# Where the expert biases enter the PSUM banks: by matmuls of a selected row, or by copies of rows broadcast in DMA

## The diff under test

The biases of each tile's expert are loaded from DRAM, broadcast to all 128 partitions, by two transfers a tile on SyncE's queue (128x1024 and 128x256 in fp32). ScalarE copies them into the two gate and value banks and into the output bank ahead of the products, which all accumulate with start=False. The bias matmuls, `sel`, and the preparation of bf16 parts in the routing stage are gone. Twenty small matmuls with start=True open the six banks once.

```diff
                                                 sem("e_shift_ready"))
         e_w_first = nc.alloc_semaphore("e_first_experts_loaded")
         e_ld = [nc.alloc_semaphore(f"e_rows_loaded{n}") for n in range(U)]
+        e_bgl = [nc.alloc_semaphore(f"e_gate_value_bias_loaded{n}") for n in range(2)]
+        e_bol = [nc.alloc_semaphore(f"e_out_bias_loaded{n}") for n in range(U // 2)]
+
+        def bias_load(sp, j, u):
+            e = sp.value_load(expert_reg[0:1, bass.ds(j, 1)], min_val=0, max_val=EXP - 1)
+            row = bias_in[bass.ds(e, 1), :]
+            sp.dma_start(bias_gv[u % 2][:, :], row[:, 0:2 * FF].to_broadcast([P, 2 * FF])).then_inc(e_bgl[u % 2], 16)
+            sp.dma_start(bias_o[u % (U // 2)][:, :], row[:, 2 * FF:].to_broadcast([P, D])).then_inc(e_bol[u % (U // 2)], 16)
         r_iota, r_wg = sem("r_iotas"), sem("r_gate_loaded")
         r_vd, r_rd, r_nb, r_xt = sem("r_variances"), sem("r_roots"), sem("r_shifts"), sem("r_normalized")
         r_t, r_tc, r_g = sem("r_transposed"), sem("r_copied"), sem("r_gate_product")
@@ -996,13 +1001,7 @@
             sp.wait_ge(c_wo, 2 * NBLK)
             for e in range(FIRST):
                 sp.dma_start(experts[:, e, :].bitcast(fp32), expert_w[:, e * EW:(e + 1) * EW]).then_inc(e_w_first, 16)
-            sp.dma_start(rowc[:, :], rowc_in).then_inc(e_rowc, 16)
             store(NBLK - 2)
-            sp.wait_ge(e_zero, 1)
-            for g, (col, width) in enumerate(BIAS):
-                for n in range(PARTS):
-                    at = STRIP * g + n * EXP
-                    sp.dma_start(bias_f[at:at + EXP, 0:width], bias_in[:, col:col + width]).then_inc(e_bias, 16)
             sp.wait_ge(e_fill, 1)
             sp.dma_start(routed[EXP * REGION:, :], fill[:, :]).then_inc(e_filled, 16)
...
@@ -1019,6 +1018,8 @@
             for u in range(U):
                 row = sp.value_load(row_reg[0:1, u:u + 1], min_val=0, max_val=EXP * REGION)
                 sp.dma_start(rows4[u][:, :], routed[bass.ds(row, P), :]).then_inc(e_ld[u], 16)
+            for u in range(2):
+                bias_load(sp, u, u)
             sp.wait_ge(c_st, 16 * NBLK)
             sp.wait_ge(e_shs, 16)
 
...
@@ -1648,18 +1648,6 @@
                 nc.vector.memset(ones8[:, :], 1.0)
                 cp(tile_no[:, :], tile_no_i[:, :])
                 early.link(ts(tile_row[:, :], tile_no_i[:, :], float(P), None, MUL))
-
-            def expert_bias():
-                dve.wait_ge(e_rowc, 16)
-                dve.wait_ge(e_bias, 16 * PARTS * len(BIAS))
-                early.link(cp(row_expert[:, :], rowc[:, 0:1].broadcast_to([P, P])))
-                for n in range(PARTS):
-                    early.link(cp(bias_p[:, :], bias_f[:, :]))
-                    if n == 0:
-                        early.link(ts(biases[:, :], bias_p[:, :], rowc[:, 1:2], None, MUL))
-                    else:
-                        early.link(stt(biases[:, :], bias_p[:, :], rowc[:, 1 + n:2 + n], biases[:, :], MUL, ADD))
-                    early.link(tt(bias_f[:, :], bias_f[:, :], bias_p[:, :], SUB))
 
...
                 if i == NBLK - 1:
                     expert_prep()
-                if i == NBLK:
-                    expert_bias()
                 if following:
                     scan_products(i + 1, 1)
                     scan_sums(i + 1, 1)
...
         padding = sb("padding", [P, U])
...
@@ -1854,9 +1840,19 @@
                 row = sp.value_load(row_reg[0:1, bass.ds(j, 1)], min_val=0, max_val=EXP * REGION)
                 sp.dma_start(rows4[u][:, :], routed[bass.ds(row, P), :]).then_inc(e_ld[u], 16)
 
+            for u in range(2, U):
+                sp.wait_ge(e_pregv, u - 1)
+                if u >= U // 2:
+                    sp.wait_ge(e_prey, u - U // 2 + 1)
+                bias_load(sp, u, u)
             with sp.Fori(1, N_TILES // U) as i:
                 for u in range(U):
+                    sp.wait_ge(e_pregv, i * U + u - 1)
+                    sp.sem_inc(e_sp_on)
+                    sp.wait_ge(e_prey, i * U + u - U // 2 + 1)
+                    sp.sem_inc(e_sp_on)
                     load(i * U + u, u)
+                    bias_load(sp, i * U + u, u)
             for u in range(U):
                 sp.wait_ge(e_sc[u], 16 * (N_TILES // U))
 
@@ -1906,32 +1902,21 @@
                     last = nc.tensor.transpose(b_x[:, c * P:(c + 1) * P], rows4[u % U][:, c * P:(c + 1) * P], ident[:, :])
                 last.then_inc(e_t, 1)
 
-            def bias_rows(g, dst, u):
-
-                strip = slice(STRIP * g, STRIP * (g + 1))
-                mm(dst, sel[u % U][strip, :], biases[strip, 0:BIAS[g][1]], start=True, stop=False)
-
-            def gate_value(j, u, out_j=None, out_u=0):
+            def gate_value(j, u):
 
                 e = pe.value_load(expert_reg[0:1, bass.ds(j, 1)], min_val=0, max_val=EXP - 1)
 
                 pe.wait_ge(e_w_rest, pe.value_load(need_reg[0:1, bass.ds(j, 1)], min_val=1, max_val=1 + 16 * (EXP - FIRST)))
                 pe.wait_ge(e_xs, j + 1)
-                pe.wait_ge(e_sel, j + 1)
-                if not (isinstance(j, int) and j < 2):
-                    pe.wait_ge(e_hid, j - 1)
-                bias_rows(0, b_gv[u % 2][0][:, :], u)
-                bias_rows(1, b_gv[u % 2][1][:, :], u)
-                if out_j is not None:
-                    out_bias(out_j, out_u)
+                pe.wait_ge(e_pregv, j + 1)
                 hi, lo, bf = xT[u % 2]
                 for n, done in enumerate((e_g, e_v)):
                     dst = b_gv[u % 2][n]
                     for c in range(DC):
                         w, w_low = weights(e, n * HI + c * FF, FF)
-                        mm(dst[:, :], hi[:, c, :], w, start=False, stop=False)
-                        mm(dst[:, :], lo[:, c, :], w, start=False, stop=False)
-                        last = mm(dst[:, :], bf[:, c, :], w_low, start=False, stop=c == DC - 1)
+                        mm(dst[:, :], hi[:, c, :], w, start=False, stop=False, skip_group_check=True)
+                        mm(dst[:, :], lo[:, c, :], w, start=False, stop=False, skip_group_check=True)
+                        last = mm(dst[:, :], bf[:, c, :], w_low, start=False, stop=c == DC - 1, skip_group_check=True)
                     last.then_inc(done, 1)
 
             def hidden_back(j, u):
@@ -1942,31 +1927,24 @@
                     last = nc.tensor.transpose(b_h[:, c * P:(c + 1) * P], hid[:, c * P:(c + 1) * P], ident[:, :])
                 last.then_inc(e_th, 1)
 
-            def out_bias(j, u):
-                if not (isinstance(j, int) and j < 2):
-                    pe.wait_ge(e_ye, j - 1)
-                bias_rows(2, b_y[u % 2][:, 0:D], u)
-
             def out_rows(j, u):
                 e = pe.value_load(expert_reg[0:1, bass.ds(j, 1)], min_val=0, max_val=EXP - 1)
                 pe.wait_ge(e_hs, j + 1)
+                pe.wait_ge(e_prey, j + 1)
                 hi, lo, bf = hT4[u % 2]
                 dst = b_y[u % 2][:, 0:D]
                 for c in range(FC):
                     w, w_low = weights(e, 2 * HI + c * D, D)
-                    mm(dst, hi[:, c, :], w, start=False, stop=False)
-                    mm(dst, lo[:, c, :], w, start=False, stop=False)
-                    last = mm(dst, bf[:, c, :], w_low, start=False, stop=c == FC - 1)
+                    mm(dst, hi[:, c, :], w, start=False, stop=False, skip_group_check=True)
+                    mm(dst, lo[:, c, :], w, start=False, stop=False, skip_group_check=True)
+                    last = mm(dst, bf[:, c, :], w_low, start=False, stop=c == FC - 1, skip_group_check=True)
                 last.then_inc(e_y, 1)
 
             def step(j, u, turn):
 
                 known = isinstance(j, int)
-                out_j, out_u = (j - 1, u - 1 if u else U - 1) if not known or j >= 1 else (None, 0)
                 if not known or j + 1 < N_TILES:
-                    gate_value(j + 1, u + 1, out_j, out_u)
-                else:
-                    out_bias(out_j, out_u)
+                    gate_value(j + 1, u + 1)
                 if not known or j + 2 < N_TILES:
                     rows_in(j + 2, u + 2, turn + (u + 2) // U)
                 if not known or j < N_TILES:
@@ -1974,6 +1952,10 @@
                 if not known or j >= 1:
                     out_rows(j - 1, u - 1 if u else U - 1)
 
+            for dst in (*b_gv[0], *b_gv[1], b_y[0][:, 0:D], b_y[1][:, 0:D]):
+                for c in range(dst.shape[1] // P):
+                    last = mm(dst[:, c * P:(c + 1) * P], ones_bf[:, :], ones_bf[:, :], start=c == 0, stop=False, skip_group_check=True)
+            last.then_inc(e_open, 1)
             rows_in(0, 0, 0)
             rows_in(1, 1, 0)
             pe.wait_ge(e_w_first, 16 * FIRST)
@@ -2010,21 +1992,44 @@
                     act.wait_ge(e_sc[u % U], turn * 16)
                 fn(y4[u % U][:, :], b_y[u % 2][:, 0:D], ACT.Copy, scale=weight4[:, u % U:u % U + 1]).then_inc(e_ye, 1)
 
+            def bias_gate_value(j, u, turn):
```

(43 more changed lines are left out.)

## What the kernel has to compute

```python
B, S, H, DFF, E, K = (2, 512, 256, 512, 8, 2)
xt = x.reshape(-1, H)                      # 4096 tokens
topv, topi = jax.lax.top_k(xt @ Wg.T, K)
w = jax.nn.softmax(topv, axis=-1)
comb = jnp.einsum('tke,tk->te', jax.nn.one_hot(topi, E, dtype=x.dtype), w)
g = jnp.einsum('th,efh->etf', xt, W1) + b1[:, None, :]
v = jnp.einsum('th,efh->etf', xt, W2) + b2[:, None, :]
h = jax.nn.silu(g) * v
eo = jnp.einsum('etf,ehf->eth', h, W3) + b3[:, None, :]
out = jnp.einsum('eth,te->th', eo, comb)
```

## The kernel as it stood

| | before |
|---|---|
| time, median of 3 runs (lowest to highest) | 1833.79 us (1831.24 to 1834.64) |
| the profiled execution: its own time, its span | 1834.22 us, 1832.5 us |
| PE busy | 1558.1 us (85%) |
| DVE busy | 1238.0 us (68%) |
| ACT busy | 834.1 us (46%) |
| POOL busy | 446.4 us (24%) |
| mean granted TensorE clock | 0.925 |
| experts<-expert_weights on ScalarE's queue | 6 transfers of 2304.0 KB, 21.9 us to landing |
| rows<-routed_rows on SyncE's queue | 72 transfers of 130.0 KB, 2.0 us to landing |

### Profiler output for the unedited kernel

One profiled execution on the slowest core, in us unless ns is written; L12 is line 12 of the kernel. 1 busy time (PEld: TensorE's weight loads), 2 busy tenths in 40 slices (PEclk: granted clock), 3 DMA queues, 4 the chain that ended last, 5 costly groups with the idle time before them and its releaser, 6 DMA issues. The chain is left out here.

```text
span 1832.5 us, 26761 instructions
## 1 busy us (share of the span) xinstructions
PE 1558.1 (85%) x8341; PEld 1247.7 (68%) x8378; DVE 1238.0 (68%) x3030; ACT 834.1 (46%) x1324; POOL 446.4 (24%) x387
## 2 busy tenths in 40 slices
PE   2599999999999999994699999996619999999960
PEld 2487878787887878773588887786616666666640
DVE  7656666566657566446788999998335666666648
ACT  4444445353444445314466686665513333333323
POOL 0110202020111111112244555555521111111123
PEclk7699999999999999997799999998859999999995
DMA  7110303020202111113000101113257111111127
GB/s 290 35 52 1 101 9 99 12 86 24 78 32 72 38 58 52 47 53 132 0 24 6 39 28 46 36 35 137 86 182 308 51 49 49 49 46 49 43 100 291
DMA packets 69252, 134.00 MB, mean 73 GB/s; under 512 B 9144, under 2 KB 46320, under 8 KB 65952
## 3 DMA queue, kind: packets, MB, share of 16 engines
q1 hardware_dynamic: 61760, 100.59, 16.2%
q0 software_dynamic: 6528, 17.97, 2.7%
q10 hardware_dynamic: 864, 14.16, 1.8%
HBM read 77.79 MB, written 54.89 MB: 72 GB/s over the span
## 5 line engine op out<-in xcount | busy, mean ns | idle before, releaser
L345 POOL CAST piece_hi<-piece 128x512 fp32r<-128x512 f32 x48 | 37.3, 778 | 616.4 <-DMA piece<-in_m_dram 616.4
L562 ACT ACTIVATE f<-bank,vecs 128x512 f32<-128x512 f32 x128 | 87.4, 689 | 216.0 <-PE bank L404 210.8
L1932 PE MATMUL bank<-experts,xT_hi 128*128 x288 | 162.7, 565 | 0.0
L1880 POOL DMA_INDIRECT expert_rows<-y,dest_i x72 | 68.7, 955 | 350.4 <-ACT y L2011 350.4
L404 PE MATMUL bank<-yt_hi,w 128*128 128x512 f32 x256 | 113.7, 444 | 41.9 <-DVE f L706 26.7
L1994 ACT ACTIVATE xT_hi<-bank 128x256 fp32r<-128x256 f32 x72 | 27.6, 384 | 214.5 <-PE bank L1906 185.4
L1933 PE MATMUL bank<-experts,xT_lo 128*128 x288 | 114.1, 396 | 0.0
L404 PE MATMUL bank<-yt_lo,w 128*128 128x512 f32 x256 | 111.1, 434 | 0.0
L1062 POOL TENSOR_TENSOR k_lo<-kg,k_hi 128x512 fp32r<-128x512 f32 x64 | 90.1, 1408 | 83.9 <-ACT kg L1323 83.2
L2054 DVE CAST xT_bf<-bank 128x256 bf16<-128x256 f32 x72 | 30.5, 424 | 115.0 <-ACT xT_hi L1994 115.0
L1957 PE MATMUL bank<-experts,hTe_hi 128*128 x288 | 104.1, 363 | 0.2
(11 more groups left out here) (415 smaller groups left out, 4922.2 us busy)
## 6 DMA issues: line engine op xcount, KB each, us to landing
experts<-expert_weights ACTq DMA_DIRECT2D x6, 2304.0 KB, 21.9
piece<-in_m_dram SPq DMA_DIRECT2D x48, 256.0 KB
expert_weights<-piece_hi SPq DMA_DIRECT2D x48, 256.0 KB, 2.0
rows<-routed_rows SPq DMA_DIRECT2D x72, 130.0 KB, 2.0
fy<-expert_rows SPq DMA_DIRECT2D x8, 1024.0 KB, 14.4
expert_weights<-piece_lo SPq DMA_DIRECT2D x48, 128.0 KB, 2.0
routed_rows<-fill SPq DMA_DIRECT2D x41, 130.0 KB, 2.4
experts<-expert_weights SPq DMA_DIRECT2D x2, 2304.0 KB, 12.0
```

The lines of the kernel that those rows point to most:

```text
L345: nc.gpsimd.tensor_copy(piece_hi[:, :], piece[:, :]).then_inc(w_hi, 1)
L562: fn(f2[:, m % 2, :], ff[m % 4][:, :], ACT.Gelu, scale=vec(scale, m)).then_inc(s_out, 1)
L1880: nc.gpsimd.indirect_dma_start(expert_out, bass.IndirectOffsetOnAxis(ap=dest_i[:, u:u + 1], axis=0), y4[u][:, :], None).then_inc(e_sc[u], 16)
L1932: mm(dst[:, :], hi[:, c, :], w, start=False, stop=False)
```

## A guess before measuring

The prediction took TensorE to set the pace of the expert stage. Its terms, 0 for the new wait, 3 for SyncE's loads and 5 for DMA contention, summed to 8 us slower: 1842 us, range 1818 to 1866.

## Measured

New time over old: 1.0238, so slower.

The changed kernel takes 1877.2 us, median of 4 runs (1874.08 to 1878.89), against 1833.6 us (1831.24 to 1834.64): the ratio is 1.0238 with a 95% interval of 1.0220 to 1.0255, so it is 43.6 us slower. The prediction was 1842 us, with a range of 1818 to 1866.

The account below looks back on a forecast made before the run.

Parts of the forecast that it names:

- The DMA contention at the start: Start of the expert stage: DMA engines full with expert weights, third and following tiles need 640 KB each; 5 us slower.
- The new wait of TensorE for the copies: Each tile: second bias copy ends at 1609.43, TensorE starts at 1609.53, the usual 5.4 us a tile; counted 0.
- What the bias matmuls were worth: Expert stage: three bias matmuls hold back the products by 0.32 us a tile, 23 us over 72 tiles.
- the strongest way to end faster: ScalarE's SBUF copies take clearly less than 0.60 us, most of the 23 us stays: about 1814 us; faster 0.25.
- VectorE's split of the biases: Ahead of the expert stage: the split goes, but VectorE waits 2.79 us for TensorE behind it; gives nothing.
- SyncE's four loads ahead of the stage: Just ahead of the expert stage: four more transfers and two register loads on SyncE add about 3 us, on the path.
- The direction, slower: Whole kernel: slower given a chance of 0.62, faster 0.25, within 0.2% 0.13.
- The bias loads did fit later: Later in the expert stage: DMA share is 0.19 and the 118 GB/s of bias loads fit.

## Afterwards

### Why the prediction was wrong

The kernel became 43.6 us slower (ratio 1.0238, 1.0220 to 1.0255); 8 us slower were forecast. The main cause is that ScalarE's bias copies depend on transfers that are issued two tiles ahead, at the moment when six transfers of expert weights (2304 KB each) fill the DMA engines: one bias load took 32.06 us, and the first eight tiles 71.8 us instead of 44.9. With those early loads alone left out (the tiles then take what lies in the buffers) the kernel took 1854.5 us, 23 us less. The rest is mainly that every later tile takes 5.680 us instead of 5.454 (14 us over 63 tiles), because the copies on ScalarE put off both the release of the banks and the silu. In the profiled executions, which differ by 39.9 us, the end adds 1.6 us and all that lies between a store of the routing stage and the first tile 0.7, less a lead of 3.5 us that the changed one had before that store.

**The DMA contention at the start: 5 us forecast, 23 us measured. This is the step that failed worst.** The prediction saw the engines full (share 1.00, 418 GB/s) and 640 KB more a tile, but put 5 us on it without working it out. By bytes there is little to pay: 640 KB at 418 GB/s take 1.6 us. What counts is turns. In the stall the two queues (the weights' and SyncE's) moved 377 packets each in 15 us, 6.34 MB of weights and 0.07 MB of SyncE's: one for one. Over 16 DMA engines that is one turn in 15 x 16 / 377 = 0.64 us as a mean; a turn with a piece of the weights (18,432 bytes) takes 0.69. A tile's biases are 8 + 8 pieces on each engine, so 16 x 0.64 = 10 us a tile, twice a tile's period. In front of them stood a load of the row shifts, 64 pieces of 16 bytes an engine; when the bias load was issued, 481 of the 1024 were still to move, 30 turns an engine or some 19 us, and the engines didn't get through them evenly: the last started 28.3 us later. A count of pieces would have shown the stall. The page "DMA: Bandwidth & Descriptors" of the Trainium skill, section "Queues, rings and completion order", says that each DMA engine serves its queues in turn, a packet at a time; the counts of 377 and 377 agree. It gives about 9 to 17 descriptors as typical for a packet; in this trace the two queues changed after every single piece. With the small load moved behind the loop the copy of tile 2's bias could start 12.4 us behind the issue of its load instead of 32, but the next two took 23.0 and 22.6 and the kernel still took 1871.95 us; with the weights issued one a tile it took 1865.43 us, because row loads then stood behind the weights as well. So neither order of these transfers gave the 23 us back. Loads issued with more notice, or behind the weights on the same queue, were not run. The stall also left TensorE idle for 24.63 us, and behind it the granted clock was 0.50: the next gate and value products took 5.20 us instead of 2.87, 2.3 us more. The prediction had no term for that.

**The new wait of TensorE for the copies: forecast to end where the matmuls ended before, at 5.41 us a tile, for 0 us in all; measured 5.60 in 29 of 50 tiles, and 14 us in all.** The wait is there as forecast, its size was off. The path from the first product to the hidden copy is 3.73 us as forecast, the two copies end 1.61 us behind the start of the hidden copy (1.58 forecast), but from there to the first product it is 0.26 us and not 0.1, a term for which the prediction gave no row. Sum 5.60 instead of 5.41. But this wait alone doesn't set the period, as the next step shows.

**What the prediction didn't see at all is a second loop that is as long.** It treated TensorE as free to start as soon as the banks are ready. But TensorE's stream has a wait for the multiply of the hidden values in its middle, and in the kernels with the copies the first product of the next tile came no sooner than 3.68 us behind it. With the wait for the second copy taken away (a semaphore for each copy) the kernel took 1872.9 us and the period stayed at 5.669; a wait marked "issue" had taken the place of the wait for the copy. With, besides, the output copy of 0.39 us moved behind the silu, the period fell to 5.416 us and the time to 1858.86 us, with the same number of copies and the same loads. So the steady loss comes from the order of work on ScalarE and not from DMA traffic (its share was 0.56 there, more than the 0.53 of the change) or from ScalarE's writing to PSUM. That the multiply is what holds the products is read from these distances and from a time that came out as worked out from them (1856 us forecast for the moved copy); which instruction of TensorE's stream takes the 3.7 us, no run has shown. Nor was the copy moved with the wait for both copies kept, so how the two share the 14 us stays open.

**What the bias matmuls were worth: 0.32 us a tile or 23 us forecast; measured 9.2 us.** With the three matmuls simply left out of the kernel before, it took 1824.22 us against 1833.44 (ratio 0.9945, 0.9929 to 0.9962). The gap between the first bias matmul and the first product is right, but when it closes, the period falls by 0.085 us and the other 0.24 turn into waiting. So taking them away with all else in place brings about 9 us, and the strongest way to end faster, with most of the 23 us kept (1814 us), did not exist. That way also asked for copies out of SBUF of clearly less than 0.60 us: they take 0.595 us, the copy out of PSUM 0.597. The page "ScalarE: Activation LUTs" of the Trainium skill, section "Step-by-step: what each stage is for", calls ScalarE's way to PSUM faster than that to SBUF; in these two durations, which differ also in where they read, nothing of it is to be seen.

**What held.** VectorE's split of the biases gave next to nothing: its wait for TensorE grew from 2.79 to 8.50 us, and from a store ahead of it to the first row load the changed kernel took 78.8 us instead of 80.4. SyncE's four loads ahead of the stage were put at 3 us and took 3.2 of its queue, of which at most 2.4 us reached the first product. The direction, slower, was forecast too. The bias loads did fit later (share 0.53, 4.0 us to landing).

### What to carry to other kernels

When a step that lives on data in SBUF is made to depend on a load for each tile, look first at the moment when the DMA engines are fullest, and count pieces in turns with the other queue, not bytes; a transfer of 16 KB in pieces of 16 bytes has 64 turns on each engine, as many as 4 MB in pieces of 4 KB, and holds up what stands behind it in the same queue. Before pricing work taken off the busiest engine by its duration, leave it out for one run: the next wait may be a tenth of a microsecond behind. And a copy put on a side engine should stand behind what the main engine waits for next: moving one copy of 0.39 us behind the silu was worth 14 us once each of the other two copies had its own semaphore.

### What the runs showed of the hardware

- Two queues with work on the same DMA engines took turns packet by packet, whatever the sizes: 377 packets with 6.34 MB against 377 with 0.07 MB in 15 us. Beside pieces of 18,432 bytes, 16 bytes cost a turn of 0.69 us.
- 512 KB read from one row of 4 KB and written to all 128 partitions landed in 4.0 us (median) when the engines had room, and in up to 33 us when they had not.
- Between the end of the multiply that TensorE's stream waits for and the first product some twenty instructions on, the seven kernels with the copies never had less than 3.68 us, with medians of 3.74 to 3.80, though the engine itself stood idle for 0.5 us and more in many tiles. The kernel before without its bias matmuls had a median of 3.72 (shortest 3.39).
- From the end of a ScalarE copy into a bank to the first product that waits for it, the shortest distance was 0.25 us.
- TensorE was idle for 24.63 us in the stall; behind it the granted clock was 0.50 (1.2 GHz) from 1405 to 1410 us, and twelve products took 5.20 us that take 2.87 at 1.00 (2.4 GHz).
